# First feed-forward of a two-layer decoder: expert lists in blocks of 128 rows instead of 256, four blocks a round

## The diff under test

A block has 128 rows and lies with one row to a partition. A round takes four blocks (a "quad") in one load and one store, so 80 quads of 512 rows stand where 96 pairs of 512 rows stood. ScalarE alone copies transposed rows and results out, 128 x 1024 at a time; VectorE copies the weights of four experts. The first product becomes eight multiplications of 128 columns, in place of four of 256. The first gathers need 24 quads, in place of 40 pairs. In the order of work, two of three quads of the first 24 are followed by a unit, and every second one later. The residual and shared rows of a step are added up in a buffer of their own, sent to the output's place in memory, and loaded from there into one of two accumulators as the sums of the step begin. The weights' part ("weigh") stays one a round. Less of `lists` is cleared: 20 pieces of 2 MB, in place of 24, with 6 of them in the first three steps, in place of 10.

```diff
@@ -25,9 +25,10 @@
 E0, H0, HS, ES = 64, 64, 512, 2
 E1, H1, K1 = 8, 512, 2
 K0 = 8
-R0 = 2 * P
-PAIRS0 = (NT * K0 // R0 + E0) // 2
-ROWS0 = 2 * PAIRS0 * R0
+R0 = P
+QUADS0 = -(-(NT * K0 // R0 + E0 - 1) // 4)
+ROWS0 = 4 * QUADS0 * R0
+CLEAR = 16
 R1 = P
 PAGES1 = (NT * K1 + E1 * (R1 - 1)) // R1
...
@@ -327,13 +328,13 @@
 
         def blanks(i):
 
-            most = [(NB * P * K0 * (n + 1) // R0 + E - 1) // 8 + 1 for n in range(STEPS)]
+            most = [(NB * P * K0 * (n + 1) // R0 + E - 1) // CLEAR + 1 for n in range(STEPS)]
             return range(most[i - 1] if i else 0, most[i])
 
         def clearing(n):
 
             if n < 3:
-                return [(0, at) for at in blanks(0)[(n * 10 + 2) // 3:((n + 1) * 10 + 2) // 3]]
+                return [(0, at) for at in blanks(0)[n * 2:(n + 1) * 2]]
             return [(n - 2, at) for at in blanks(n - 2)] if n - 2 < STEPS else []
 
...
@@ -1128,40 +1130,53 @@
 
 
 
-    begun = (PAGES_OF_STEP[0] + 1) // 2
-    order, unit, eighth = [], [0], [0]
+    begun = -(-PAGES_OF_STEP[0] // 4)
+    order, unit, eighth, weigh, to_send = [], [0], [0], [0], []
 
     def units(n):
         for _ in range(n):
-            s = unit[0] // UNITS - 1
-            if unit[0] <= TOTAL and (unit[0] % UNITS or s < 3 or eighth[0] > (s - 1) * K0 + 4):
+            if unit[0] <= TOTAL:
                 order.append(("unit", unit[0]))
+                if to_send:
+                    order.append(("send", to_send.pop()))
                 if unit[0] and unit[0] % UNITS == 0:
                     order.append(("base", unit[0] // UNITS - 1))
+                    to_send.append(unit[0] // UNITS - 1)
                 unit[0] += 1
 
...
         for _ in range(n):
-            if eighth[0] < STEPS * K0 and ("base", eighth[0] // K0) in order:
+            if eighth[0] < STEPS * K0:
                 order.append(("sum", eighth[0]))
                 if eighth[0] >= K0 and eighth[0] % K0 == 4:
                     order.append(("norm", eighth[0] // K0 - 1))
                 eighth[0] += 1
 
-    units(18)
-    for j in range(PAIRS0):
-        order.append(("pair", j))
-        if 0 < j <= 6 * STEPS:
-            order.append(("weigh", j - 1))
+    def weights(n):
+        for _ in range(n):
+            if weigh[0] < 6 * STEPS:
+                order.append(("weigh", weigh[0]))
+                weigh[0] += 1
+
+    units(FIRST_UNITS)
+    for j in range(QUADS0):
+        order.append(("quad", j))
+        if to_send:
+            order.append(("send", to_send.pop()))
         if j < begun:
-            units(1 if j % 6 == 5 else 0)
+            if j:
+                weights(1)
+            units(0 if j % 3 == 0 else 1)
         else:
-            units(1)
+            weights(1)
+            units(1 if j % 2 else 0)
         if j >= begun + 2:
             sums(1)
     while unit[0] <= TOTAL:
         units(1)
         sums(1)
+    if to_send:
+        order.append(("send", to_send.pop()))
     sums(STEPS * K0)
     return [job for job in order if job[0] not in ("sum", "norm") or job < (job[0], LATE // K0 if job[0] == "norm" else LATE)]
...
         def bank(name):
             return ctx.enter_context(nc.psum_tensor(f"e_{name}", [P, 512], F32))
 
-        xp = [bank(f"xp{h}") for h in range(2)]
+        xp = ctx.enter_context(nc.psum_tensor("e_xp", [P, 2, 512], F32))
         hp = bank("hp")
-        yp = [bank(f"yp{h}") for h in range(2)]
+        yp = ctx.enter_context(nc.psum_tensor("e_yp", [P, 2, 512], F32))
         sp_h = bank("sp_h")
         sp_y = [bank(f"sp_y{k}") for k in range(2)]
         picked = spare[:, 0:NG * NB * DM].rearrange("p (g b n) -> p g b n", g=NG, b=NB)
-        acc = [spare[:, n:n + NB * DM].rearrange("p (b n) -> p b n", b=NB) for n in (4096, 5120, 7168)]
+        acc = [spare[:, n:n + NB * DM].rearrange("p (b n) -> p b n", b=NB) for n in (5120, 7168)]
+        base = spare[:, 4096:5120].rearrange("p (b n) -> p b n", b=NB)
...
-        of_page_i = sb("of_page_i", [P, 2, 2], I32)
-        of_page = sb("of_page", [P, 2])
-        plan_i = sb("plan_i", [1, P, 2], I32)
+        number = sb("number", [P, 4])
+        sums = sb("sums", [P, 4])
+        of_page_i = sb("of_page_i", [P, 2, 4], I32)
+        of_page = sb("of_page", [P, 4])
+        plan_i = sb("plan_i", [1, QUADS, 4], I32)
         x = sb("x", [P, NX, 2, 2, DM])
-        xt = sb("xt", [P, 2, 2, KC, R0])
-        w1s = sb("w1s", [P, NW, 2, KC, H0])
-        w2s = sb("w2s", [P, NW, DM + 1])
-        ht = sb("ht", [P, 2, R0])
+        xt = sb("xt", [P, 2, 2, 2, KC, P])
+        w1s = sb("w1s", [P, NW1, 2, 2, KC, H0])
+        w2s = sb("w2s", [P, NW2, 2, DM + 1])
+        ht = sb("ht", [P, 2, 2, R0])
         y = sb("y", [P, NY, 2, 2, DM])
-        passed = y[:].rearrange("p a b c n -> p (a b c n)")[:, 0:2 * STEPS * E0].rearrange("p (h n) -> p h n", h=2)
+        passed = y[:].rearrange("p a b c n -> p (a b c n)")[:, 0:4 * STEPS * E0].rearrange("p (g n) -> p g n", g=4)
         sw1 = sb("sw1", [P, KC, ES * HS])
         sw2 = sb("sw2", [P, UNITS, DM])
         sb1 = sb("sb1", [P, UNITS])
...
-        def rows_of(dram, at):
-            return dram[at * R0:(at + 1) * R0, :].rearrange("(p t) n -> p t n", t=2)
+        def rows_of(dram, j):
+            return dram[4 * j * R0:4 * (j + 1) * R0, :].rearrange("(h a p) n -> p h a n", h=2, a=2)
 
         def scale(pool, s):
             pool.wait_ge(mv_done, s + 1)
...
-            pool.dma_start(acc[s % NA], by_step[s * P:(s + 1) * P]).then_inc(acc_in[s % NA], 16)
+            pool.wait_ge(base_sent, 16 * (s + 1))
+            if s >= NA:
+                pool.wait_ge(stored[s % NA], 16 * (s // NA))
+            pool.dma_start(acc[s % NA], out_by_step[s * P:(s + 1) * P]).then_inc(acc_in[s % NA], 16)
 
         def gather(pool, c):
             s, k = c // K0, c % K0
             if k == 0:
                 for n in range(NY):
-                    pool.wait_ge(sent[n], 32 * len(range(n, (PAGES_OF_STEP[s] + 1) // 2, NY)))
+                    pool.wait_ge(sent[n], 16 * len(range(n, -(-PAGES_OF_STEP[s] // 4), NY)))
+            if k == 1:
+                load_base(pool, s)
             if s >= 1 and k == 4:
                 scale(pool, s - 1)
-            if s >= 2 and k == 1:
-                store(pool, s - 2)
-            if s >= 2 and k == 3 and s - 2 + NA < STEPS:
-                load_base(pool, s - 2 + NA)
+            if s >= 1 and k == 7:
+                store(pool, s - 1)
             if c >= NG:
                 pool.wait_ge(summed, c - NG + 1)
             for b in range(NB):
                 pool.indirect_dma_start(
                     out=picked[:, c % NG, b, :], out_offset=None,
-                    in_=results[0:(PAGES_OF_STEP[s] + 1) // 2 * 2 * R0, :],
+                    in_=results[0:-(-PAGES_OF_STEP[s] // 4) * 4 * R0, :],
                     in_offset=bass.IndirectOffsetOnAxis(ap=slots[:, b, s, k:k + 1], axis=0)).then_inc(got[c % NG], 16)
 
         def add_up(dve, n):
             s, k = n // K0, n % K0
-            dve.wait_ge(sy_used, s + 1)
+            if k == 0:
+                dve.wait_ge(acc_in[s % NA], 16 * (s // NA + 1))
             if n:
                 dve.wait_ge(summed, n)
             dve.wait_ge(got[n % NG], 16 * NB * (n // NG + 1))
...
-            def load_pair(j):
+            def load_quad(j):
                 if j >= NX:
-                    for h in range(2):
-                        sp.wait_ge(x_full[h], j - NX + 1)
-                for h in range(2):
-                    sp.dma_start(x[:, j % NX, h], rows_of(lists, 2 * j + h)).then_inc(x_in[j % NX], 16)
-
-            def store_pair(j):
-                for h in range(2):
-                    sp.wait_ge(y_done[h], j + 1)
-                    sp.dma_start(rows_of(results, 2 * j + h), y[:, j % NY, h]).then_inc(sent[j % NY], 16)
-
-            def load_acc(s):
-                sp.dma_start(acc[s], by_step[s * P:(s + 1) * P]).then_inc(acc_first[s], 16)
+                    sp.wait_ge(x_full, j - NX + 1)
+                sp.dma_start(x[:, j % NX], rows_of(lists, j)).then_inc(x_in[j % NX], 16)
+
+            def store_quad(j):
+                sp.wait_ge(y_done, j + 1)
+                sp.dma_start(rows_of(results, j), y[:, j % NY]).then_inc(sent[j % NY], 16)
+
+            def load_rows(s):
+                if s:
+                    sp.wait_ge(base_sent, 16 * s)
...
@@ -1385,37 +1403,41 @@
                 sp.dma_start(a, b).then_inc(consts2, 16)
             load_w2(0)
             load_shared(1)
-            for s in range(2):
-                load_acc(s)
...
             load_route(0)
             shared = 2
-            for of_before, count in put_before:
-                sp.wait_ge(of_before, count)
-            load_acc(2)
-            sp.wait_ge(put, 16 * NB * K0)
-            for j in range(NX):
-                load_pair(j)
             for kind, n in order:
-                if kind == "pair":
-                    if n + NX < PAIRS:
-                        load_pair(n + NX)
```

(177 more changed lines are left out.)

18 lines of the change are left out of this document (7 added, 11 removed).

## The computation

```python
probs = softmax(xf @ router_w + router_b)            # xf: 4096 x 256, 64 experts
tw, ti = top_k(probs, 8); tw = tw / tw.sum(-1)
for e in range(64):                                  # W1: 256 x 64, W2: 64 x 256
    h = silu(xf @ W1[e] + B1[e]) @ W2[e] + B2[e]
    routed += where(ti == e, tw, 0).sum(-1)[:, None] * h
shared = sum(silu(xf @ SW1[i] + SB1[i]) @ SW2[i] + SB2[i] for i in range(2))   # 512 hidden each
x = layernorm(x + routed + shared)
```

## Where the time went without the edit

| | before |
|---|---|
| time, median of 3 runs | 2038.27 us (2036.12 to 2039.69) |
| time of the profiled execution | 2038.35 us |
| its span | 2036.5 us |
| PE busy | 1754.7 us (86%) |
| DVE busy | 1188.7 us (58%) |
| ACT busy | 617.5 us (30%) |
| POOL busy | 774.0 us (38%) |
| PE in the chain that ended last | 74% |
| DMA queue q1, whole span | 208607 packets, 245.74 MB, 36.3% of 16 engines |
| DMA queue q0 (gathers and GpSimd's copies), 640 to 1140 us | 11856 packets, 33.70 MB, 23.9% of 16 engines |
| gathers of `results` (L1294) | 256, mean 994 ns on POOL, 219 of them in 640 to 1140 us |

### Profiler output for the unedited kernel

One profiled execution on the slowest core, in us unless ns is written; L12 is line 12 of the kernel. 1 busy time (PEld: TensorE's weight loads), 2 busy tenths in 40 slices (PEclk: granted clock), 3 DMA queues, 4 the chain that ended last, 5 costly groups with the idle time before them and its releaser, 6 DMA issues.

```text
span 2036.5 us, 48732 instructions
## 1 busy us (share of the span) xinstructions
PE 1754.7 (86%) x19529; PEld 1375.2 (68%) x19529; DVE 1188.7 (58%) x2878; ACT 617.5 (30%) x1019; POOL 774.0 (38%) x896
## 2 busy tenths in 40 slices
PE   4889999997389999878999568999997499999994
PEld 2567777776255666545666346777775399999994
DVE  3457677776303676655655456766765244665564
ACT  0223233333013555433444223344432111111110
POOL 0011666666770002677666741222322301222323
PEclk9899999998589999988999778988988599999997
DMA  9803654555796788888887832211100512223322
GB/s 339 275 25 118 203 185 162 172 187 198 257 287 219 269 280 282 272 272 287 271 265 261 255 132 77 82 43 44 44 33 33 180 52 71 91 90 95 101 91 71
DMA packets 241420, 339.60 MB, mean 167 GB/s; under 512 B 28475, under 2 KB 168495, under 8 KB 240431
## 3 DMA queue, kind: packets, MB, share of 16 engines
q1 hardware_dynamic: 208607, 245.74, 36.3%
q0 software_dynamic: 32592, 90.74, 14.3%
HBM read 161.41 MB, written 174.98 MB: 165 GB/s over the span
## 4 chain that ended last, share of the span: by engine, by line
PE 74%; POOL 7%; DVE 4%; DMA 4%; issue 4%; ACT 4%; SPq 2%; DVEq 0%; POOLq 0%; ACTq 0%
PE d_gp L1942 6%; PE d_up L1942 6%; PE d_yp L1954 6%; PE e_sp_h L1605 4%; PE bank L1069 4%; PE e_sp_y L1614 4%; PE e_yp L1593 4%; PE wide L1054 4%; PE e_hp L1582 4%; PE e_xp L1570 3%; PE bank L1077 3%; PE bank L889 3%; PE wide L1057 3%; PE wide L1041 3%; ACT pt L546 3%
## 5 line engine op out<-in xcount | busy, mean ns | idle before, releaser
L1294 POOL DMA_INDIRECT big<-results,slots x256 | 254.4, 994 | 314.0 <-DMA results<-e_y 191.9
L488 POOL DMA_INDIRECT lists<-big,slots x160 | 155.2, 970 | 79.6 <-issue 48.3
L546 ACT ACTIVATE pt<-wide 77x2048 f32<-77x2048 f32 x64 | 119.9, 1874 | 153.2 <-PE wide L1057 152.2
L738 DVE RECIPROCAL rden<-bank 128x256 f32<-128x256 f32 x64 | 112.3, 1754 | 60.9 <-PE bank L1069 59.8
L1942 PEld LDWEIGHTS d_gp<-d_xt,d_ws 128*128 128x128 f32 x1136 | 139.5, 194 | 4.5 <-issue 1.0
L1842 ACT ACTIVATE d_gate<-d_gp 128x512 f32<-128x512 f32 x71 | 42.4, 597 | 327.3 <-PE d_gp L1942 327.3
L1942 PE MATMUL d_gp<-d_xt,d_ws 128*128 128x128 f32 x1136 | 140.1, 277 | 0.6 <-issue 0.6
L1942 PE MATMUL d_up<-d_xt,d_ws 128*128 128x128 f32 x1136 | 139.5, 276 | 0.0
L1308 DVE SCALAR_TENSOR_TENSOR big<-big,weights 128x256 f32<-128x256 f32 x256 | 107.1, 480 | 51.9 <-DMA big<-results,slots 50.6
L1570 PE MATMUL e_xp<-e_ident,e_x 128*128 128x128 f32 x768 | 105.5, 282 | 35.8 <-DVE e_xt L1439 27.4
L449 POOL TENSOR_TENSOR rs<-mv,eps 128x4 f32<-128x4 f32 x32 | 6.7, 208 | 338.4 <-DVE mv L595 338.2
(11 more groups left out here) (270 smaller groups left out, 3595.5 us busy)
## 6 DMA issues: line engine op xcount, KB each, us to landing
lists<-zero SPq DMA_DIRECT2D x24, 2048.0 KB, 15.7
e_x<-lists SPq DMA_DIRECT2D x192, 256.0 KB
results<-e_y SPq DMA_DIRECT2D x192, 256.0 KB, 3.3
d_x<-lists SPq DMA_DIRECT2D x71, 128.0 KB, 2.2
results<-d_y SPq DMA_DIRECT2D x71, 128.0 KB, 1.7
e_w<-in_L_w SPq DMA_DIRECT2D x2, 4096.0 KB, 30.0
x<-in_x SPq DMA_DIRECT2D x8, 512.0 KB, 5.5
xt<-in_x_t SPq DMA_DIRECT2D x32, 128.0 KB, 3.3
```

Of the source, the lines that this page charges most:

```text
L488: pool.indirect_dma_start(out=lists, out_offset=bass.IndirectOffsetOnAxis(ap=slots[:, b, i, k:k + 1], axis=0), in_=z2[i % 3][:, b, :], in_ ...
L546: empties(nc.scalar.activation(pt[0:CTX, p % 2].rearrange("k (j n) -> k j n", j=4), ps[0:CTX], ACT.Exp, scale=score_scale), job)
L738: step(nc.vector.reciprocal(rden[:, p % 2], ps[:, KC * P:]))
L1294: pool.indirect_dma_start(out=picked[:, c % NG, b, :], out_offset=None, in_=results[0:(PAGES_OF_STEP[s] + 1) // 2 * 2 * R0, :], in_offset= ...
```

## Forecast, written ahead of the run

TensorE was taken to bound the early rounds (132 us against about 160), DMA the late 56 (347 us against about 345); the feed falls some 25 us, other effects about cancel, giving 2014 us, range 1988 to 2040.

## Timing with the edit

The changed kernel takes 2020.73 us (median, 2011.66 to 2028.29) against 2039.69 us of the kernel before, timed beside it: 19 us less.

A forecast was written before the change was run, and what follows sets the result against it.

The forecast's parts named there:

- Sixteen rounds go, the first part falls from about 160 to 132 us: Rounds ahead of the gathers: 24 in place of 40, with two thirds of a unit each, 132 us against about 160.
- 3.1 + 2.4: Time in us of one early round: 3.1 for the round, 2.4 for two thirds of a shared unit.
- The late part stays near 345 us, held by DMA at 6.2 us a round: Last 56 rounds: DMA binds at 6.2 us with unevenness, 347 us against about 345 for pairs 40 to 95.
- 5.2 us a round: Late rounds: GpSimd's (POOL's) four gathers, 0.99 us each and 0.3 us apart; DMA was held to weigh more.
- 97 engine-us a round: DMA work of a late round: 51 for its rows, 35 gathers, about 11 the rest; over 16 engines 6.1 us.
- A packet of 1 KB takes 50 ns against 92 ns for 2 KB: Estimated DMA packet times in the feed, giving 51 engine-us a round in place of 47.
- The feed falls by 25 us, and the start and the clock cancel: Feed falls some 25 us, on the path; less clearing at the start and a slightly restless clock about cancel.
- The way to slower (7.0 us a round at a falling clock): Late rounds: 1 KB pieces and PE's dropping clock give 392 us, about 2055 in all; slower by over 0.2%: 0.15.

## Looking back

### Why the time came out as it did

**The main cause.** The change made the kernel some 18 us faster (2020.73 us against 2039.69 us, ratio 0.9912, interval 0.9887 to 0.9937) because blocks of 128 rows need 80 rounds in place of 96, and the sixteen that went all stood ahead of the first gather. With sixteen rounds put back there, the kernel took 2068.98 us (ratio 1.0168): 52 us more. So 34 us of this gain were given back by the rest of the change, and the traces show where.

**Where the gain went.** The change also took thirteen shared units (each two products of the shared feed-forward, 3.64 us of TensorE together) out of the rounds behind the first gather. Ten of them now stand ahead of it, where TensorE works almost without a gap (16.32 us for three rounds and two units), 36 us of its work. There sixteen rounds went (3.35 us each before, 54 us), and each of the other 24 takes 3.01 us in place of 3.35 us (8 us); less the 36 us that is some 25 us, but the stretch up to the first gather fell only from 164.5 to 146.9 us. About 5 us of what is missing lie in the first rounds, at a granted clock of 0.81 from 631 to 655 us, where the kernel before had 1.00; 2 us lie between TensorE's work on the last of these rounds and the first gather (11.6 us, 9.9 us before). Nor were the ten units a pure loss there: with twelve units (44 us) taken out of these 24 rounds the stretch got only 22 us shorter, because the rounds then waited for VectorE.

The last 56 rounds lost 47 us of TensorE's work and fell by 17 us only, from 344.6 to 327.3 us, because TensorE had for the most part stopped being the limit there. The windows of the two whole stretches, the kernel before and then the changed one (us, then busy us and count of PE, PEld, DVE, ACT, POOL, PE clock, DMA share, GB/s):

```profile
800.00:1141.00 341.00, 313.73 (x1755) 203.00 (x1752) 207.14 (x567) 141.73 (x253) 235.34 (x242) 0.95 0.82 268
```

```profile
778.00:1105.00 327.00, 277.65 (x2025) 200.26 (x2022) 222.98 (x736) 159.31 (x242) 246.21 (x240) 0.93 0.90 291
```

TensorE's busy time falls from 313.7 to 277.7 us, and GpSimd's rises from 235.3 to 246.2, to which 77.7 us of gaps ahead of its instructions come: it waits for VectorE for 1.8 us of the 327. The same gaps in the kernel before, and then what TensorE and VectorE waited for in the changed kernel (total us, times, longest us):

```profile
POOL big L1294 <- issue: 98.4, 211, 10.5
```

```profile
DVE big L1325 <- DMA big<-results,slots: 45.1, 24, 5.6
PE e_hp L1607 <- DVE e_w1s L1512: 40.7, 15, 5.6
```

Nearly every gather has a gap of 0.30 us ahead of it for which the profile names no other engine. Counting it in, GpSimd was occupied for 299 of 341 us before the change (235.3 + 211 x 0.30) and for 308 of 327 us after it (246.2 + 206 x 0.30). So GpSimd's stream of gathers has little room left, and it sets the pace for the most part. By these waits it reaches TensorE by way of VectorE: VectorE waits 45.1 us for gathered rows, and TensorE 40.7 us for the expert weights that VectorE copies behind its additions. With one gather of four left out, the stretch fell to 304 us, the kernel to 1986.78 us (ratio 0.9750), and these two waits to 15.6 and 20.7 us; with arithmetic of 1.22 us in the gather's place, the stretch was 320 us and the kernel 2000.71 us (0.9840). It is not the only limit: 54 gathers of 1.42 us, 77 us of GpSimd's time, were left out for 23 us, and with fourteen units more (51 us of TensorE's work) in the last 56 rounds they took 18 us longer. The Trainium skill's DMA: Bandwidth & Descriptors, section "SWDGE vs HWDGE vs iDMA", says that the descriptors of DMAs issued from GpSimd are computed by software on it; the 0.95 us and more that each of these gathers occupies GpSimd agree with that.

Another 13 us went at the end. Three of the thirteen units stand behind the last round, with that round's own unit 12.3 us of TensorE, and the last shared rows then go to memory before the next layer's loads may begin: 36.3 us from the last copy to the next layer's first multiplication, and 22.9 us before. With 42 units placed in the late rounds in place of 28, only one unit's second product stood behind the last round; this stretch then took 27 us, and the kernel 2005.83 us (0.9863, 0.9824 to 0.9902).

**The prediction, point by point.**

- *Sixteen rounds go, the first part falls from about 160 to 132 us.* The price of a round was right: 3.01 us measured in the first part, 5.44 us with its share of units, for which 3.1 + 2.4 was set. The part was 146.9 us all the same, 15 us over the forecast, and fell by 17.6 us and not 28. The sum held no clock below full speed in the first rounds (about 5 us), and nothing for the last of the 24 rounds, whose results must be copied and stored before a gather may read them (11.6 us from TensorE's work on that round and its unit to the first gather).
- *The late part stays near 345 us, held by DMA at 6.2 us a round.* That something other than TensorE would bind was right. What binds was wrong, and so was the size, 327.3 us or 5.84 us a round: DMA was held to bind through its 1 KB pieces, and GpSimd was set at 5.2 us a round and thereby ruled out. It is the reverse. With 2 KB pieces again the late part took 328 us, as with 1 KB pieces, and the kernel 2015.21 us (0.9902, 0.9872 to 0.9932). The step that failed is the choice between these two sums. That for DMA, 97 engine-us a round, measured 84 (0.90 x 16 x 5.84). That for GpSimd had the gather at 0.99 us and a gap of 0.3 us; measured were 1.058 us, 0.36 us of gap on average, and 19 us in all for the steps' own loads, stores and scaling, which were not in the sum, 0.35 us a sum: 6.06 us for each of 54 sums.
- *A packet of 1 KB takes 50 ns against 92 ns for 2 KB.* Measured were 47 ns for 942 B in the changed kernel and 75 ns for 1592 B with 2 KB pieces again: 6 per cent less for a byte, where the forecast had 8. It did not matter: the DMA share of 0.90 in the late part was not its limit.
- *The feed falls by 25 us, and the start and the clock cancel.* That the measured time lies near the forecast of 2014 us is luck in its terms. In the traces the first part fell by 17.6 us where 28 were forecast, the late part by 17.3 us where it was to grow by 2, and the end, which was not in the sum at all, grew by 13.4 us; the errors have opposite signs and all but cancel.
- *The way to slower (7.0 us a round at a falling clock).* It did not come: the granted clock was 0.94 from 970 to 1070 us, where it had been 1.00, but the rounds took 5.84 us.

**What stays open.** Why a gather occupies GpSimd longer than before the change (1.058 us against 0.994 us) is not shown; the DMA share rose from 0.82 to 0.90, but with arithmetic in the fourth gather's place it was 1.088 us at a share of 0.86. What held the late part at 304 us, with a gather of each sum left out, was not tried either: TensorE was busy for 272 us of it, and VectorE waited 24.3 us for shared rows that this change sends by way of memory. In the changed kernel that wait is 20.3 us in the late part, and no run took it away. The route load's waits, 48.3 us of VectorE's idle time in all, cost nothing measurable: with a second buffer they were all but gone from the late part (4.1 us of 23.1), and the kernel took 2016.74 us (0.9914, 0.9890 to 0.9939).

### What to carry to other kernels

Work taken out of a stage is worth its full price only up to the point where another engine's stream binds. So add up each engine's stream with its gaps and its small chores, the issuing of indirect DMAs included, before work is shifted from one stage to another. Shift filler work to where TensorE has idle time, not to where it is the limit. And look at what stands behind the last round: a shared result that must go through memory there holds up everything that waits for the phase to end.

### What the runs showed of the hardware

- Eight multiplications of 128 columns into 64 of the columns of the array took as long as four of 256 (1.02 us a round on the chain, against 1.01 us), though they need twice the weight loads (16 in the trace, 8 before).
- ScalarE copied 128 x 1024 float32 out of two banks in 1.02 us, against 0.60 us for 128 x 512: two banks at once save 0.18 us a copy.
- An indirect DMA of 128 rows of 1 KB occupied GpSimd for 0.94 us at the least (median 0.953 us), with a gap of 0.30 us ahead of nearly every one, so that they came 1.25 us apart at best: 105 GB/s for gathers of this size from GpSimd's one stream.
